# A decoder layer's attention written out as a line of 16 units, its experts halved over the slots and its banks in turn

### What does this kernel compute?

```python
x = _layernorm(x + _L0_attn_ref(x, L0_attn_w_qkv, L0_attn_w_out), axis=-1)
x = _layernorm(x + _L0_xattn_ref(x, ctx_1024, ctx_1024, q_w, q_b, k_w, k_b, v_w, v_b, o_w, o_b), axis=-1)
x = _layernorm(x + _L0_ffn_ref(x, router_w, w1, w2, shared_gate_up, shared_down, shared_gate_w), axis=-1)
# attention A, 16 heads of 8: softmax(q k^T * 8**-0.5) v, then w_out
# attention B: q, k with bias and rope; each query sees the keys up to its own place (window 64 = sequence)
# experts:
h = silu(einsum('nd,edf->nef', xf, w1)); ye = einsum('nef,efd->ned', h, w2)
routed = einsum('ne,ned->nd', combine, ye)
shared = silu(gate) * up @ shared_down; shared = sigmoid(xf @ shared_gate_w) * shared
```

### What does the change do?

The loop and its steps are replaced by one written-out list of 16 units (attention, group): A0 A1 A2, then B and A in turn, B5 B6 B7 last. In slot s the unit s has its exponentials, context and output; unit s+1 its scores and maxima; unit s+2 its projections and stacking. The experts of a B unit are cut into a first half in the slot after it and a second half in the slot after that. PSUM banks are taken in turn from two rings, with a wait on what emptied a bank last. The context and the sums of the exponentials are computed head by head, in matmuls with 64 moving columns that add up the two heads of a pair from a v tile with zeros, so the later multiplication and addition of halves becomes one multiplication. Normalised rows are computed on GpSimd instead of VectorE. The maxima are kept and turned in float16; several tiles have two or more buffers.

```diff
+LEAD = 3
+UNITS = [("A", n) for n in range(LEAD)]
+for n_ in range(NG):
+    UNITS.append(("B", n_))
+    if n_ + LEAD < NG:
+        UNITS.append(("A", n_ + LEAD))
+NU = len(UNITS)
+SLOT = {u: i for i, u in enumerate(UNITS)}
+FIRST_SLOT, LAST_SLOT = -2, NU + 2
+def unit(s):
+    return UNITS[s] if 0 <= s < NU else None
+def experts_at(s):
+    first = unit(s - 1)
+    second = unit(s - 2)
+    return (first[1] if first and first[0] == "B" else None,
+            second[1] if second and second[0] == "B" else None)
+def normed_at(s):
+    return experts_at(s - 1)[1]
...
+            def stack_for_scores(a, n, part):
+                if n > 0:
+                    sp.wait_ge(scores_written[a], 8 * n)
+                sp.wait_ge(spilled[part + a], 16 * n + 16)
+                if part == "q":
+                    stack_rows(a, "q")
+                else:
+                    stack_blocks(a, "k")
...
+            def slot(s):
+                u, v, w, after = unit(s), unit(s + 1), unit(s + 2), unit(s + 3)
+                if after:
+                    load_input(*after)
+                if u and v and u[0] == v[0]:
+                    order = "kq"
+                    for part in order:
+                        stack_for_t(*v, part)
+                if v:
+                    maxima(*v)
+                if w:
+                    a, n = w
+                    first, second = ("q", "k") if a == "A" else ("k", "q")
+                    free_scratch(a, n)
+                    spill(a, n, first)
+                    spill(a, n, second)
+                    if n == 0:
+                        sp.wait_ge(zeroed[a], ZERO_FILLS[a])
+                    stack_for_scores(a, n, first)
+                    stack_for_scores(a, n, second)
+                    if not (v and v[0] == a):
+                        stack_for_t(a, n, first)
+                        stack_for_t(a, n, second)
+                if v and v[0] == "A":
+                    n = v[1]
+                    if n > 0:
+                        sp.wait_ge(res_ready["A"], n)
+                    sp.dma_start(xn[:], x[n]).then_inc(xn_in, 16)
+                done = normed_at(s)
+                if done is not None:
+                    sp.wait_ge(normed["C"], done + 1)
+                    sp.dma_start(out[done], moe[:, done % 2]).then_inc(stored, 16)
...
+            def norm_rows(n, j, source, dst):
+                pool.wait_ge(var_ready[j], 4 * n + 4)
+                pool.tensor_tensor(veps[:], mean_var[j][:, :, 1], eps[:], ALU.add).then_inc(veps_ready[j], 1)
+                pool.wait_ge(veps_ready[j], n + 1)
+                pool.tensor_tensor(rstd[j][:], veps[:], half_neg[:], ALU.pow).then_inc(rstd_ready[j], 1)
+                pool.wait_ge(rstd_ready[j], n + 1)
+                for t in range(TILES):
+                    ins = pool.tensor_scalar(dst[:, t, :], source[:, t, :], mean_var[j][:, t, 0:1],
+                                             rstd[j][:, t:t + 1], ALU.subtract, ALU.mult)
+                ins.then_inc(normed[j], 1)
...
+            free_when = {}
+            turn_of = {"vector": 0, "scalar": 0}
+            def claim(where, emptied, value):
+                if where.name in free_when:
+                    semaphore, count = free_when[where.name]
+                    pe.wait_ge(semaphore, count)
+                free_when[where.name] = (emptied, value)
+                return where
+            def next_bank(ring, what, emptied, value):
+                banks = vector_banks if ring == "vector" else scalar_banks
+                place[what] = claim(banks[turn_of[ring] % len(banks)], emptied, value)
+                turn_of[ring] += 1
+                return place[what]
...
+            def context(a, n, t):
+                if t == 0:
+                    pe.wait_ge(v_placed[a], 2 * n + 2)
+                    claim(ctx_bank, ctx_kept[a], n + 1)
+                    claim(y_bank, res_ready[a], n + 1)
                 for i in range(2):
                     pe.wait_ge(probs_ready[a], 8 * n + 2 * t + i + 1)
-                    if t == 2 and i == 0:
-                        pe.wait_ge(ctx_kept[a], 2 * n + 1)
-                    pairs = range(4 * i, 4 * i + 4)
-                    for p in pairs:
-                        c, at = p % 4, (t % 2) * 256 + i * P
-                        mo = pe.matmul(ctx_bank[32 * c:32 * c + 32, at:at + P], v_block[a][:, t, p, :],
-                                       probs[:, t % 2, p * P:(p + 1) * P], start=True, stop=True,
-                                       skip_group_check=True)
-                    if t % 2 == 1 and i == 1:
+                    at = (2 * t + i) * S
+                    for x in range(2):
+                        for c in range(4):
+                            p = 4 * i + c
+                            mo = pe.matmul(ctx_bank[32 * c:32 * c + 32, at:at + S],
+                                           v_block[a][:, PAIRS * t + p, 32 * x:32 * x + 32],
+                                           probs[:, t % 2, p * P + x * S:p * P + x * S + S],
+                                           start=(x == 0), stop=(x == 1), skip_group_check=True)
+                    if t == TILES - 1 and i == 1:
                         mo.then_inc(ctx_written[a], 1)
-                    for p in pairs:
-                        c = p % 4
-                        md = pe.matmul(den_bank[32 * c:32 * c + 32, 0:P], den_ones[:, 2 * t + i, :],
-                                       probs[:, t % 2, p * P:(p + 1) * P], start=(t == 0 and i == 0),
-                                       stop=(t == TILES - 1 and i == 1), skip_group_check=True)
+                    for x in range(2):
+                        for c in range(4):
+                            p = 4 * i + c
+                            md = pe.matmul(y_bank[32 * c:32 * c + 32, 0:S], den_ones[:, 4 * t + 2 * i + x, :],
+                                           probs[:, t % 2, p * P + x * S:p * P + x * S + S],
+                                           start=(t == 0 and i == 0 and x == 0),
+                                           stop=(t == TILES - 1 and i == 1 and x == 1), skip_group_check=True)
                 md.then_inc(probs_used[a], 1)
...
-            def spread_sums(n, a, u):
-                if u == 0:
-                    pe.wait_ge(inv_ready[a], 2 * n + 2)
-                else:
-                    pe.wait_ge(ctx_n_ready[a], 2 * n + 1)
-                for k in range(4):
+            def spread_sums(a, n):
+                pe.wait_ge(inv_ready[a], 2 * n + 2)
+                for k in range(8):
                     for part in (inv_hi, inv_lo):
-                        mm = pe.matmul(y_bank[:, k * P:(k + 1) * P], spread[:, 4 * u + k, :], part[:],
+                        mm = pe.matmul(y_bank[:, k * S:(k + 1) * S], spread[:, k, :], part[:],
                                        start=(part is inv_hi), stop=(part is inv_lo))
                 mm.then_inc(spread_written[a], 1)
...
+            def slot(s):
+                u, v, w = unit(s), unit(s + 1), unit(s + 2)
+                before = unit(s - 1)
+                early_v = v and not u
+                if early_v:
+                    project_v(*v)
+                for t in range(TILES):
+                    if u:
+                        t_scores(*u, t)
+                        if t > 0:
+                            context(*u, t - 1)
+                    if t == 1 and before and before[0] == "B":
+                        logits(before[1])
+                    if v:
+                        scores(*v, t)
+                if u:
+                    context(*u, TILES - 1)
+                experts(s, 0)
+                if v:
+                    turn_maxima(*v)
+                    if not early_v:
+                        project_v(*v)
+                experts(s, 1)
+                if u:
+                    spread_sums(*u)
+                if w and w[0] == "A":
+                    project_first(w[1], "q")
+                if w and w[0] == "B":
+                    project_roped(w[1], "k", 0)
+                    project_roped(w[1], "k", 1)
+                experts(s, 2)
+                if u:
+                    out_project(*u)
+                if w and w[0] == "A":
+                    project_first(w[1], "k")
+                if w and w[0] == "B":
+                    project_roped(w[1], "q", 0)
+                    project_roped(w[1], "q", 1)
+                experts(s, 3)
+                experts(s, 4)
+                if u:
+                    turn(*u)
+            pe.wait_ge(first_in, 32)
             pe.wait_ge(w_split, 1)
...
+            def inverse_sums(a, n):
                 dve.wait_ge(probs_used[a], 4 * n + 4)
-                dve.reciprocal(inv_den[:], den_bank[:, 0:P]).then_inc(inv_step[a], 1)
-                dve.wait_ge(inv_step[a], 2 * n + 1)
-                dve.tensor_tensor(inv_own[:], inv_den[:], own_head[:], ALU.mult).then_inc(inv_step[a], 1)
```

(205 more changed lines are left out.)

1171 lines of the change are left out of this document (398 added, 773 removed).

### What does the profiler show before the change?

How to read it: one execution, slowest core, us unless ns; L and a number is a source line. 1 busy time by engine, 2 the same in 40 slices (tenths; PEclk the granted TensorE clock), 3 DMA queues, 4 the chain that set the end, 5 groups by cost and what they waited for, 6 DMA issues and landing times.

```text
span 571.0 us, 14901 instructions
## 1 busy us (share of the span) xinstructions
PE 425.0 (74%) x5732; PEld 296.7 (52%) x5732; DVE 400.2 (70%) x1097; ACT 243.9 (43%) x430; POOL 113.0 (20%) x116
## 2 busy tenths in 40 slices
PE   2048534964999599977999689968986899687683
PEld 1015412743666466745666456655664676565462
DVE  6983524375757787778877896779677966783765
ACT  2214021622564356545553457235742565145061
POOL 9201130114002400131112202130204011300001
PEclk9998756996899989998999799989998899788888
DMA  6614725384136623363247414841473005400000
GB/s 212 201 26 146 105 48 111 106 105 77 33 89 127 91 34 101 117 104 56 75 137 83 73 56 141 99 73 56 120 108 76 12 22 71 74 6 22 1 0 37
DMA packets 44234, 46.17 MB, mean 81 GB/s; under 512 B 5664, under 2 KB 39456, under 8 KB 44064
## 3 DMA queue, kind: packets, MB, share of 16 engines
q1 hardware_dynamic: 44192, 45.60, 38.5%
HBM read 34.83 MB, written 10.49 MB: 79 GB/s over the span
## 4 chain that ended last, share of the span: by engine, by line
PE 49%; DVE 28%; issue 9%; ACT 7%; POOL 3%; DMA 3%; DVEq 1%; SPq 0%; POOLq 0%; ACTq 0%
PE bank L477 8%; PE bank L566 8%; PE bank L513 6%; PE bank L541 6%; PE bank L520 5%; PE bank L444 4%; DVE x L998 3%; PE bank L445 3%; DVE moe_sum L1075 3%; PE bank L446 3%; DVE neg_maxA L959 3%; PE bank L467 2%; DVE neg_maxB L959 2%; DVE ctx_n L979 2%; PE bank L532 2%
## 5 line engine op out<-in xcount | busy, mean ns | idle before, releaser
L796 ACT ACTIVATE probs<-bank 128x512 f32<-128x512 f32 x128 | 69.4, 593 | 46.6 <-PE bank L477 46.4
L566 PE MATMUL bank<-w,act_h 128*128 128x128 f32 x512 | 77.9, 304 | 6.9 <-DVE moe_sum L1075 5.2
L566 PEld LDWEIGHTS bank<-w,act_h 128*128 128x128 f32 x512 | 71.2, 213 | 18.4 <-issue 7.5
L812 ACT ACTIVATE act_h<-bank 128x512 f32<-128x512 f32 x72 | 41.8, 594 | 67.9 <-PE bank L446 67.3
L1075 DVE SCALAR_TENSOR_TENSOR moe_sum<-bank,gate,moe_sum 128x128 f32<-128x128 f32 x224 | 62.6, 342 | 4.0 <-PE bank L566 3.2
L946 DVE SCALAR_TENSOR_TENSOR roped<-bank,bias_s,rows 128x512 f32<-128x512 f32 x32 | 24.0, 748 | 43.7 <-PE bank L446 43.7
L520 PE MATMUL bank<-probs,den_ones 128*32 128x128 f32 x1024 | 53.0, 278 | 0.0
L959 DVE TENSOR_REDUCE neg_maxB<-bank 128x8 f32<-128x512 f32 x64 | 41.0, 684 | 16.4 <-PE bank L477 15.3
L395 POOL TENSOR_TENSOR rope_sum<-roped 128x512 f32<-128x512 f32 x16 | 20.4, 1275 | 139.4 <-DVE roped L946 139.4
L477 PE MATMUL bank<-k_blockA,q_rowsA 128*64 128x256 f16 x256 | 23.7, 297 | 28.4 <-DVE neg_maxA L959 20.5
L959 DVE TENSOR_REDUCE neg_maxA<-bank 128x8 f32<-128x512 f32 x64 | 40.4, 683 | 4.4 <-PE bank L477 3.9
(11 more groups left out here) (156 smaller groups left out, 883.9 us busy)
## 6 DMA issues: line engine op xcount, KB each, us to landing
q_rowsA<-split_A SPq DMA_DIRECT2D x24, 128.0 KB
k_blockA<-split_A SPq DMA_DIRECT2D x96, 32.0 KB
k_rowsA<-split_A SPq DMA_DIRECT2D x24, 128.0 KB
q_blockA<-split_A SPq DMA_DIRECT2D x96, 32.0 KB
k_blockB<-split_B SPq DMA_DIRECT2D x48, 64.0 KB
k_rowsB<-split_B SPq DMA_DIRECT2D x24, 128.0 KB
q_rowsB<-split_B SPq DMA_DIRECT2D x24, 128.0 KB
q_blockB<-split_B SPq DMA_DIRECT2D x48, 64.0 KB
```

Source lines behind the costliest of these rows:

```text
L566: mm = pe.matmul(out_bank[:, t * P:(t + 1) * P], source[:, t * P:(t + 1) * P], w[:, W_2 + e, :], start=True, stop=True)
L796: act.activation(probs[:, t % 2, half * 512:half * 512 + 512], t_bank[half][:, :], ACT.Exp, scale=SCALE).then_inc(probs_ready[a], 1)
L812: act.activation(act_h[:, e % 2, :], t_bank[e % 2][:, :], ACT.Silu, scale=1 / W_SCALE).then_inc(silu_ready, 1)
```

### How long did it take before?

| | before |
|---|---|
| median of 3 runs | 570.1 us |
| profiled execution, its own time | 572.76 us |
| its span | 571.0 us |
| TensorE matmul busy | 425.0 us (74%), 5732 instructions |
| VectorE busy | 400.2 us (70%) |
| ScalarE busy | 243.9 us (43%) |
| GpSimd busy | 113.0 us (20%) |
| mean DMA rate | 81 GB/s |
| chain that ended last | PE 49%, DVE 28%, issue 9%, ACT 7%, POOL 3%, DMA 3% |

### What was expected?

The kernel before was taken as bound by TensorE and one serial chain per step. 570 - 80 (waits) - 16 (slow clock) + 55 (doubled matmuls) + 16 (stack waits) = 545 us, 505 to 580 us in 8 of 10 cases.

### What happened to the run time?

Change in run time: +20.4%.

The changed kernel takes 687.82 us (median of 4 runs, 681.93 to 691.76) beside 570.48 us of the kernel before on the same chip: 1.2045 times as long, 95% interval 1.1933 to 1.2157. The forecast was 545 us, faster.

What follows compares the result with a forecast made beforehand.

Steps and rivals of the forecast that it cites:

- about 1 us of waiting per unit for the stacks, 16 us in all: Scores of the next unit wait for stacked rows after projection, split and spill: about 1 us per unit, 16 us added.
- if all waits went: TensorE's waits, some 10 us per step, hidden under other work: 8 x 10 = 80 us would go.
- 16 us of slow clock: Matmuls that ran at a low clock behind the gap: some 2 us per step, 16 us more would go.
- The rival, normalisation on GpSimd: Follow-up experiments' rival theory: normalisation on GpSimd, in front of the turn, causes the slowdown; no chance given.
- No gain from the halved width: Context and sum products, twice as many matmuls of 64 columns instead of 128: no gain, 55 us more TensorE time.
- The way to end slower: Spill and stack not hidden, each of 16 slots waits some 4 us, on top of doubled matmuls: about 593 us.

Runs made afterwards that it cites:

- both edits: Projections early in the slot and normalised rows back on VectorE, both against the changed kernel: 595.37 us, 1.0441 times the kernel before.

### Why was the prediction wrong?

**The main cause.** The change puts the projections of the next-but-one unit behind the context and output work of a slot, while that unit's scores stand near the start of the next slot. Between them lie split, rope (for B), a spill to DRAM and stacking transfers. TensorE waits 91 us for those stacks instead of 17. With the score stacks of all later groups left out, these waits are 17.7 us and the kernel took 611 us instead of 688; with the projections moved to the front of the slot it took 620 us. So 77 of the 117 us of slowdown are what those stacks cost. The move of the projections, which changes some smaller waits too, brought 68 us back.

**The step that failed: about 1 us of waiting per unit for the stacks, 16 us in all.** The mechanism was named, the size was not worked out. The waits are 91 us over 16 units, 5.7 us each: 64.3 us in front of the eight B units, 8.0 us each, and 26.7 us in front of the eight A units, 3.3 us each. That is 74 us more than before, where the sum had 16. The 4.12 us that twelve transfers take to issue were read, but not the time that a transfer takes to land, which is the larger part. Counted along the chain of one slot of the changed kernel's profile, the query projection of a B unit starts at 399.1 us and its scores at 421.3 us. Some 2.1 us pass until VectorE, busy with residual and statistics, takes up the rotation. Then come 2 x 0.7 us of rotation, 1.3 + 0.6 + 1.1 us of sum and split, 2.6 us of spill, 0.8 us until the last of three transfers is issued, and 11.9 us until it has landed. The issue of the six blocks that stand in front (2.1 us) runs beside the spill and adds nothing; their transfer does: with the blocks issued ahead of the spill the kernel took 651 us instead of 688. Against these 22 us stand some 9 us of TensorE work (399.1 to 406.2 us, and 410.4 to 412.5 us). The kernel before has a latency of the same kind, but covers it: in one of its steps 18.6 us lie between a query projection of B and its first scores (309.35 to 327.99 us), and TensorE waits 4.64 us of them, for the turn and not for the stack.

**A second step: "if all waits went", 80 us, and 16 us of slow clock.** The longest of the old waits, for the turn, did not go: it doubled from 39.4 to 77.8 us. The change does put TensorE work between the output projection and the turn, 7.1 us of it in the slot just counted, but the chain to the turn grew too. From the end of the output projection to the turn it was 6.7 us (312.3 to 319.0 us) and is 11.3 us (399.1 to 410.4 us). Most of the growth is GpSimd's order: the variance was ready at 401.2 us, but the inverse root stood behind a rope sum and a split, and started at 405.8 us; before, it started 0.1 us after the variance. The instruction adds little in this place: the four tiles of normalised rows take 3.14 us on GpSimd and took 2.90 us on VectorE in that step of the kernel before. But VectorE could do them faster here: with the rows moved back to it, the same four took 1.11 us. The clock did not recover but fell from 0.906 to 0.817 on average. In the same slot it is 0.50, the lower of the two levels (1.2 GHz), from 408 to 423.5 us: TensorE had stopped at 406.2 us and stands still for most of the time until 421.3. It is 1.00 again from 425 us. Eight matmuls of 256 columns take 1.07 us at 422.1 us, right behind the gap, and 0.60 us at 425.6 us.

**The rival, normalisation on GpSimd.** It is a second cause that the first one covered. With the normalised rows back on VectorE alone the kernel took 678 us instead of 688, a difference that is not clear of noise: TensorE waited 31.0 us less for the turns and 34.9 us more for the stacks behind them. With the projections early, the same edit gave 24.5 us (620 to 595 us), which is clear of noise. How much of the turn's wait is GpSimd's slower instruction and how much its order is not shown apart: no run changed the order alone.

**"No gain from the halved width", 55 us.** Wrong, and it would have spoilt a right forecast too. Sixteen matmuls of 64 columns in four column groups pass in 0.22 us, where eight of 128 columns took 0.21 us: the time went with the columns in sum, 1024 in both. Busy time of TensorE is 426.5 us beside 425.0, at a lower mean clock. The 27 ns between matmuls of 9 columns over all 128 columns of the array was read as a floor for every matmul; the 27 ns between those of 128 columns in 32-column groups was equal to it by chance, and fell to 14 ns with half the width.

**The way to end slower.** It was told as 4 us in every slot for stacks not hidden, 593 us. It had the right mechanism, with 5.7 us on average in place of 4. It still had no term for a longer wait before the turns, and it kept the gains of 80 and 16 us that did not come.

**What stays open.** With both edits 595 us remain, 24.5 us over the kernel before, although a steady pair costs 58.9 and 61.5 us beside 59.5 and 59.6. The waits for the stacks that are left, 30.2 us, stand in front of four units: the first two A units and the last two B units, where units of one kind follow each other and the projections were not moved. The kernel before has two such waits, 16.7 us. Two more waits are larger than before: 29.4 us for GpSimd's low part of the inputs, none before, and 25.4 us for the turned maxima from ScalarE, 5.1 us before. No run took these apart. That 145 us follow the last turn of x1 in the changed kernel and 89 us in the one before says little by itself: three B units come behind it in the new line, and with both edits it is still 144 us.

### What carries over to other kernels?

When work is put in stages by slots, write down for each handover the place of the producer, the place of the consumer and the latency between, transfers and their queue included, and lay the longest chain first into the slot. A wait that the profile shows costs its full length only if the chain that sets the time passes through it: here 31 us less waiting before the turns was worth at most some 10 us while the stacks were waited for right behind them, and the same edit 24.5 us once they were not. Work moved from a busy engine to an idle one (71 us off VectorE here) gained nothing, since VectorE was not the limit, and put slower instructions on the chain to the turn.

### What did the runs show of the hardware that was not expected?

Small matmuls in different column groups start closer together than those over the whole array. Two sets of 16 instructions in the kernel after, and two matmuls of 64 columns over the whole array:

```profile
384.10 0.41 PE L537 MATMUL bank<-probs,den_ones 128*32 128x64 f32 x16
384.32 0.41 PE L528 MATMUL bank<-probs,v_blockB 128*32 128x64 f32 x16
...
394.02 0.19 PE L547 MATMUL bank<-inv_lo,spread 128*128 128x64 f16 x1
394.05 0.19 PE L547 MATMUL bank<-inv_hi,spread 128*128 128x64 f16 x1
```

Sixteen start within 0.22 us, 14 ns each; over the whole array it is 30 ns. The Trainium skill, TensorE: Matmul & The Clock Gate, section Back-to-back issue gap, gives about 25 ns between starts for 1 to 64 columns. The whole-array rows lie near that (30 ns here, 27 ns with 9 columns); the column-group rows lie below it, so the figure does not carry over to them.

GpSimd takes more than twice the time that VectorE takes for the same normalised rows in the same place. What answers to the earlier trace rows, and a sum of 512 columns, from the groups of GpSimd:

```profile
L365 POOL TENSOR_SCALAR resA<-resA,mean_varA,rstdA 128x128 f32<-128x128 f32 x32 | 25.1, 796 | 0.8
...
L387 POOL TENSOR_TENSOR x1b<-resA,v_bias 128x512 f32<-128x512 f32 x8 | 10.2, 1269 | 0.7 <-POOL resA L365 0.2
```

Subtract and multiply on 128 columns takes 796 ns, while an addition on 512 takes 1269 ns: four tiles cost 3.1 us, more than twice the one addition over as many elements. On VectorE the same instruction on the same tile took 344 ns with the rows moved back. In the kernel before it took VectorE 523 ns on the rows of x and 342 ns on the stored rows; what makes the difference is not shown. The Trainium skill, GPSIMD Engine Reference, section 4.1 Engine selection, calls one-input operations roughly line-rate on GpSimd; these rows, with two scalars per partition, do not show that.

Transfers land late behind others of one queue. In the slot from 399 to 421 us `q_rowsB`, three transfers of 128 KB, landed 11.9 us after the last of them was issued, behind six of 64 KB and with three of 128 KB and six of 64 KB issued after them, while a spill of 256 KB with nothing in front landed after 2.6 us. From 410 to 421 us the profile has the 16 DMA engines busy all the time (mean share 1.15) at only 93 GB/s, beside 321 GB/s in the 0.75 us around 402 us, in the first spill. So the engines were not idle while `q_rowsB` was waited for; why they move the stacks so much more slowly than a spill, though the packets of both are mostly under 2 KB, is not shown.
